# Four graph layers on one core: every engine's program reordered, PSUM banks reassigned, and the turn loop unrolled

### What is the reference?

```python
h = jnp.maximum(_layernorm(x, axis=-1), 0.0)
x = x + _L0_gnn_ref(h, adj, nodemask, L0_gnn_W, L0_gnn_b)      # relu(dis (A+I) dis (h W^T + b)) * mask
h = jnp.maximum(_layernorm(x, axis=-1), 0.0)
x = x + _L1_gnn_ref(h, adj, L1_gnn_W, L1_gnn_b, L1_gnn_alpha)  # (dis A dis + alpha I) h W^T + b
h = jnp.maximum(_layernorm(x, axis=-1), 0.0)
x = x + _L2_gnn_ref(h, adj, ...)   # conv 1 and 17 taps; exp(-dist) * adj times relu(h W^T + b); GRU over both
h = jnp.maximum(_layernorm(x, axis=-1), 0.0)
x = x + _L3_gnn_ref(h, adj, L3_gnn_W, L3_gnn_a)                # 4 attention heads, masked softmax by adj > 0
return x
```

### What does the change do?

The loop over pairs of turns is unrolled for every engine, and the branches for a register as graph number go. Each engine's `turn` gets another order, with the turn's start moved: TensorE's turn now begins with `do_nmp`. Each PSUM bank now serves several stages, and waits on whoever read the bank last replace those of the three groups. The mathematical operations are the same. The first weight transposes come ahead of the first adjacency transposes. Cut to its core:

```diff
-        LIGHT, HEAVY, LAST = 0, 2, 5
-        GRU_BANK = (HEAVY, HEAVY + 1, HEAVY + 2, HEAVY)
-        HEAD_BANK = (LAST + 2, LAST + 1, LAST, LAST + 2)
+        A_BANK = (7, 1, 6, 1)
+        H_BANK = (7, 4, 0, 7)
+        LIN_BANK = (5, 4, 6)
+        AGG_BANK = (1, 0)
+        S_BANK, CONV1_BANK = 3, 7
+        ODD_BANK, EVEN_BANK = 0, 5
+        DIST_BANK = (7, 3, 1, 6)
+        NMP_BANK = 7
+        GRU_BANK = (3, 6, 4, 0)
+        HX_BANK = (4, 6)
+        EI_BANK, GUARD_BANK, MEAN_BANK = 2, 7, 3
+        ROW_BANK = (2, 0, 3, 2)
+        ALL_BANK = (4, 2)
+        HEAD_BANK = (5, 7, 4, 6)
...
-            for g in range(FIRST, LOOP):
-                turn(g, g // 2, g % 2)
-            with eng.Fori(0, (LOOP_END - LOOP) // 2, 1) as k:
-                turn(2 * k + LOOP, k + LOOP // 2, 0)
-                turn(2 * k + LOOP + 1, k + LOOP // 2, 1)
-            for g in range(LOOP_END, END):
-                turn(g, g // 2, g % 2)
+            for g in range(FIRST, END):
+                turn(g)
...
             def do_ei(q):
-                pe.wait_ge(hx_ok, 2 * q + 1)
-                pe.matmul(bank(C1), w_ei[:, :], hT[3][:, :], start=True, stop=True, skip_group_check=True
+                pe.wait_ge(hT_ok[3], q + 1)
+                pe.wait_ge(bf_ok, 2 * q)
...
             def do_guard(q):
-                pe.wait_ge(hx_ok, 2 * q + 2)
                 pe.wait_ge(mxd_ok, q + 1)
+                if there(q + 1):
+                    pe.wait_ge(ker_ok, 4 * q + 5)
```

TensorE's turn, from the hx stage on and at the first turns:

```diff
+            def turn(g):
                 if first(g + 2):
                     turn_weights(0)
+                if there(g - 1):
+                    do_nmp(g - 1)
...
+                if there(g - 1):
+                    do_hx(g - 1, 0)
+                if there(g):
+                    do_dist(g, 1)
+                    do_conv2(g, range(12, 13))
+                if there(g - 1):
+                    do_ei(g - 1)
+                    do_hx(g - 1, 1)
+                if there(g):
+                    do_conv2(g, range(13, 14))
+                    do_conv2(g, range(14, 15))
+                    do_dist(g, 2)
+                    do_conv2(g, range(15, 19))
+                    do_dist(g, 3)
+                if there(g - 1):
+                    do_guard(g - 1)
```

ScalarE's and VectorE's turns, the parts around the guard, and VectorE's masks:

```diff
+                if there(g):
+                    exps(g, 0)
+                    relu_msg(g)
+                    exps(g, 1)
                 if there(g - 1):
                     take_ei(g - 1)
+                    take_hx(g - 1, 0)
+                    take_hx(g - 1, 1)
+                if there(g + 1):
+                    norm(1, g + 1)
+                if there(g):
+                    exps(g, 2)
...
+                if there(g):
+                    shift(2, g)
+                if first(g):
+                    weights_lo(2)
                 if there(g - 1):
                     mix(g - 1)
+                if there(g - 2):
+                    masks(g - 2, 1)
+                    masks(g - 2, 2)
...
+                if there(g + 2):
+                    variance(0, g + 2)
+                if there(g - 1):
+                    local_max(g - 1)
+                    spread_max(g - 1)
                 if there(g + 2):
                     degrees(g + 2)
```

More of the change, by code:

```diff
@@ L417, in _, with next_graph @@
             load(br_b[rows, D:4 * D], b_hh.partition_broadcast(3))
[L419 to L429, removed]
+            def next_graph(q):
+                sp.wait_ge(a_turned, 4 * q)
+                sp.wait_ge(rowsum_ok, q)
+                fetch(q, q % 2)
             def store(q):
-                done = value(q + 1)
-                sp.wait_ge(set_pool, 1)
-                sp.wait_ge(o_ok, done)
+                sp.wait_ge(o_ok, q + 1)
                 sp.dma_start(out_v[q], o_sb[:, :, :]).then_inc(stored, 16)
-            def turn(g, b):
+            def turn(g):
+                if there(g - 3):
+                    store(g - 3)
                 if there(g + 2) and past(g + 2):
[L439 to L449, removed]
+                    next_graph(g + 2)
+            run(turn)
             sp.wait_ge(stored, 16 * GRAPHS)
@@ L587, in light_a, with turn @@
                 norm(0, q)
-            def turn(g, half, b):
+            def turn(g):
+                if first(g + 2):
+                    norm_powers()
+                if there(g):
+                    residual1(g)
+                if there(g - 2):
+                    third_part(g - 2)
+                if there(g):
+                    norm(2, g)
+                if there(g + 1):
+                    dis_pow(g + 1)
+                if there(g - 1):
+                    residual2(g - 1)
+                if there(g - 3):
+                    finish(g - 3)
                 if there(g + 1):
@@ L611, in turn, with norm @@
                 if there(g - 2):
-                    fallback(g - 2, b)
-                if there(g + 1):
-                    residual1(g + 1)
+                    fallback(g - 2)
+                if there(g):
+                    kernel_adj(g, 2)
+                    kernel_adj(g, 3)
                 if there(g - 1):
[L616 to L628, removed]
+                    weigh_f(g - 1)
+            run(turn)
         @block.scalar
         def _(act):
-            def norm(i, q, src):
+            def norm(i, q):
+                src = (x_in[q % 2], x1, x2[q % 2], x3[q % 2])[i]
                 act.wait_ge(ln_nm_ok[i], q + 1)
@@ L724, in take_n @@
                 act.wait_ge(gru, 4 * q)
-                act.activation(n_hi[:, :], bank(HEAVY), ACT.Copy).then_inc(n_hi_ok, 1)
+                act.activation(n_hi[:, :], bank(NMP_BANK), ACT.Copy).then_inc(n_hi_ok, 1)
             def relu_conv(q):
@@ L810, in set_up_done, with turn @@
                 act.wait_ge(set_dve, SET_DVE)
-            def turn(g, half, b):
-                if there(g + 1):
-                    take_aT(g + 1, 1 - b, 1)
+            def turn(g):
+                if there(g - 1):
+                    relu_conv(g - 1)
+                    take_n(g - 1)
+                if there(g - 2):
+                    take_rows(g - 2, 0)
+                if there(g + 1):
+                    norm(0, g + 1)
+                if there(g - 2):
+                    first_part(g - 2)
+                if there(g - 1):
+                    gates(g - 1, 0)
+                if first(g):
+                    weights_hi(2)
+                if there(g - 2):
+                    second_part(g - 2)
+                if there(g - 1):
+                    gates(g - 1, 1)
+                    gates(g - 1, 2)
+                    gates(g - 1, 3)
+                    new_gate(g - 1)
+                if there(g - 2):
+                    take_mean(g - 2)
+                if there(g + 1):
+                    take_aT(g + 1, 0)
+                if there(g - 2):
+                    take_rows(g - 2, 1)
+                if there(g + 1):
+                    take_aT(g + 1, 1)
@@ L821, in turn @@
                 if there(g + 1):
[L822 to L825, removed]
+                    take_aT(g + 1, 2)
+                if first(g + 1):
+                    weights_hi(0)
                 if there(g - 2):
+                    take_head(g - 2, 1)
                     take_all(g - 2, 0)
                 if there(g + 1):
-                    take_hT(0, g + 1, LIGHT, lin0)
+                    take_aT(g + 1, 3)
@@ L830, in turn @@
+                if first(g):
+                    set_up_done()
                 if there(g):
-                    take_h2_hi(g)
-                    take_hT(2, g, HEAVY + 1, msg_lin)
+                    square_s(g)
+                    take_c1(g)
+                if first(g + 1):
+                    weights_hi(1)
                 if there(g - 2):
@@ L877, in turn @@
                     exp_e(g - 1)
[L878 to L891, removed]
-                if there(g - 1):
-                    take_rows(g - 1, 1)
-                    second_part(g - 1)
-                if first(g + 1):
-                    weights_hi(2)
-                    set_up_done()
-                if there(g):
-                    gates(g, 1)
-                if there(g + 2):
-                    take_aT(g + 2, b, 0)
-                    norm(0, g + 2, x_in[b])
-                if there(g):
-                    gates(g, 2)
-                    gates(g, 3)
-            run(act, turn)
+            run(turn)
         @block.tensor
@@ new lines, in turn_a @@
+                if j == 1:
+                    if there(q - 2):
+                        pe.wait_ge(ker_ok, 4 * q - 5)
+                    elif past(q):
+                        pe.wait_ge(y0_ok, q)
+                if j == 2:
+                    if there(q - 2):
+                        pe.wait_ge(q2_ok, 4 * q - 6)
+                    elif past(q):
+                        pe.wait_ge(aT_ok, 4 * q - 1)
+                    if first(q - 1):
+                        pe.wait_ge(set_dve, 10)
+                if j == 3:
```

(253 more changed lines are left out.)

535 lines of the change are left out of this document (212 added, 323 removed).

### What did one profiled run look like?

The page is one execution under the profiler, slowest core; times in us unless marked ns, Lnnn a source line. Parts: engine busy times, 40 slices in busy tenths (PEclk is TensorE's granted clock), DMA queues, the critical chain, the costliest instruction groups (busy, mean ns, idle before and its releaser), DMA issues. The chain is left out here.

```text
span 975.6 us, 23283 instructions
## 1 busy us (share of the span) xinstructions
PE 838.8 (86%) x8296; PEld 747.7 (77%) x8296; DVE 795.5 (82%) x1852; ACT 476.8 (49%) x1012; POOL 405.9 (42%) x333
## 2 busy tenths in 40 slices
PE   3689899898989899798888988798987989898844
PEld 2678789797888788697877977688886878887634
DVE  3846698898979898798887898698977989797976
ACT  2254646373645546374553646355363655536330
POOL 3224343455454452445343444544424444433433
PEclk9789999899989999899998999899997999989977
DMA  6010101020201002020200202001020200000000
GB/s 195 12 54 2 54 1 56 1 67 1 67 2 38 30 2 68 1 67 1 68 2 2 66 2 68 2 23 45 2 68 2 67 1 13 2 1 14 11 1 23
DMA packets 29139, 29.30 MB, mean 30 GB/s; under 512 B 2302, under 2 KB 20682, under 8 KB 28874
## 3 DMA queue, kind: packets, MB, share of 16 engines
q1 hardware_dynamic: 29002, 27.58, 9.3%
HBM read 23.38 MB, written 4.19 MB: 28 GB/s over the span
## 5 line engine op out<-in xcount | busy, mean ns | idle before, releaser
L1657 DVE SCALAR_TENSOR_TENSOR S<-nei,hx,adj_on 128x512 bf16<-128x512 f32 x256 | 206.4, 867 | 2.5 <-PE psum L1182 1.9
L494 POOL TENSOR_TENSOR ln_rs<-ln_ve,half_pow 128x4 f32<-128x4 f32 x64 | 86.2, 1347 | 108.6 <-DVE ln_ve L1405 98.2
L989 PEld LDWEIGHTS psum<-g,aT 128*128 128x128 f32 x1024 | 121.1, 194 | 10.0 <-issue 7.7
L989 PE MATMUL psum<-g,aT 128*128 128x128 f32 x1024 | 121.5, 278 | 1.4 <-DVE g L1462 1.4
L1182 PE MATMUL psum<-gp,S 128*128 128x66 bf16 x3072 | 104.7, 194 | 7.1 <-DVE S L1657 7.0
L1182 PEld LDWEIGHTS psum<-gp,S 128*128 128x128 bf16 x3072 | 100.7, 98 | 12.8 <-issue 9.9
L555 POOL TENSOR_TENSOR gp<-gf,gp 128x1056 bf16<-128x1056 f32 x16 | 36.2, 2264 | 136.0 <-ACT gp L786 136.0
L950 PE MATMUL psum<-c_hi,w_hi 128*128 128x258 f32 (+1 forms) x272 | 89.0, 327 | 0.0
L951 PE MATMUL psum<-c_lo,w_hi 128*128 128x258 f32 (+1 forms) x272 | 76.7, 282 | 0.0
L952 PE MATMUL psum<-c_hi,w_lo 128*128 128x258 f32 (+1 forms) x272 | 76.5, 281 | 0.0
L736 ACT ACTIVATE rz<-psum 128x256 f32<-128x256 f32 x64 | 24.4, 381 | 102.4 <-PE psum L1091 102.4
(11 more groups left out here) (235 smaller groups left out, 2348.0 us busy)
## 6 DMA issues: line engine op xcount, KB each, us to landing
a_nat<-in_adj_dram SPq DMA_DIRECT2D x16, 1024.0 KB, 5.6
x_in<-in_x_dram SPq DMA_DIRECT2D x16, 256.0 KB, 6.2
out_dram<-fm SPq DMA_DIRECT2D x16, 256.0 KB, 2.4
ker_kadj<-in_L_gnn_conv_w_dram SPq DMA_DIRECT2D x1, 1088.0 KB
rz<-in_L_gnn_w_ih_dram SPq DMA_DIRECT2D x1, 384.0 KB
gf<-in_L_gnn_w_hh_dram SPq DMA_DIRECT2D x1, 192.0 KB
q<-in_L_gnn_W_dram SPq DMA_DIRECT2D x2, 64.0 KB, 5.0
aB<-in_L_gnn_a_dram SPq DMA_DIRECT2D x1, 128.0 KB
```

The source lines that it names most:

```text
L494: pool.tensor_tensor(ln_rs[i][:, :], ln_ve[i][:, :], half_pow[:, 0:T], ALU.pow).then_inc(ln_rs_ok[i], 1)
L989: ins = pe.matmul(bank(at)[:, t * P:(t + 1) * P], aT[b][:, j, t * P:(t + 1) * P], g[:, j, :], start=(j == 0), stop=(j == T - 1), skip_grou ...
L1657: ins = dve.scalar_tensor_tensor(out=S[i % 2][:, j, :], in0=nei[:, i, :], scalar=hx[:, j, D + i:D + i + 1], in1=adj_on[b][:, j, :], op0=AL ...
```

### How fast was the old version?

| | |
|---|---|
| time, median of 3 | 973.84 us (972.66 to 975.5) |
| profiled execution | 977.41 us, span 975.6 us |
| TensorE matmul busy | 838.8 us (86%) |
| TensorE weight load busy | 747.7 us (77%) |
| VectorE busy | 795.5 us (82%) |
| ScalarE busy | 476.8 us (49%) |
| GpSimd busy | 405.9 us (42%) |
| mean granted TensorE clock | 0.94 |

### What was expected?

TensorE was taken to set the pace, busy 50.8 of 60 us, with VectorE close behind at 47.4. The terms -18 - 41 + 15 + 12 = -32 us gave about 942 us, range 915 to 972.

### Did it help?

Run time went down by 9.0%.

The changed kernel takes 886.75 us (median of 4, 884.51 to 889.9) where the kernel before takes 974.22 us in the same measurement: ratio 0.9102, 95% interval 0.9081 to 0.9124. That is 87.5 us faster.

The account below looks back on a forecast made before the run.

Parts of the forecast that it names:

- The pace: Steady stretch: TensorE sets it, busy 50.8 of 60 us, VectorE close behind at 47.4; guards come every 54.6 us.
- The loop's jump back: TensorE's four issue stops where the loop jumps: writing it out saves 13.7 us plus 4 x 1.1 of slow clock, 18 us.
- The wait for the maximum: TensorE's sixteen waits for mxd: a shorter chain removes about two thirds of 62 us, slow clock included, 41 us.
- New bank waits: Waits on the new PSUM banks create stops of their own, costing some 15 us.
- A longer start: First weight transposes, needing the scaled weights, stand ahead of the first adjacency transposes: some 12 us more.
- The clock: Behind TensorE's 16 + 4 stops matmuls take 0.42 instead of 0.28 us: 1.1 us each, about 22 us.
- The forecast's way to a slower kernel: VectorE holds masks behind gates and mix; heads 1 to 3 stop TensorE 4 us a graph: about 990 us; slower 0.14.

### Why the change gained 87 us and the forecast said 32

The main cause is that TensorE, which takes its matmuls in order, hardly stops any more. Between the first and the last guard (the matmuls that broadcast layer 3's per-head maximum, once a graph) its idle time went from 84.4 to 16.0 us, and that needs three things together. Each was measured by taking it from the changed kernel (887 us) alone: with the per-head maximum formed late again it took 934.1 us, with the waits of shared PSUM banks at the distances and GRU tiles put back 942.0 us, with the loop put back 897.1 us. By the ratios that is 43, 57 and 10 us, together more than the 87.5 us, so the parts are not independent.

**The pace.** The forecast said that TensorE sets it and VectorE follows close behind. This was right: after the change TensorE is busy 712.9 and VectorE 672.0 of 728.9 us between the first and last guards, 98% and 92%.

**The loop's jump back, forecast 18 us.** Near in size for the old order: the old kernel with only the loop written out took 952.4 instead of 976.5 us, 22 us by the ratios. Each of the four jumps came right behind the guard and its own stop of 2.98 us, and around these double stops the granted clock stood at 0.50 for 7 to 10 us, up to 3.6 of them idle, where the forecast had 3.2. In the new order the jump costs 10 us, so the term depends on what stands around it.

**The wait for the maximum, forecast 41 us.** The 41 us were two thirds of 44 us of waits and 18 us of slow clock. In the trace nearly the whole wait went, from 44.1 to 2.0 us, so two thirds was too little; in time, putting the maximum late in the new order cost 43 us, which is the size forecast. But it isn't a gain of the early maximum alone. The same move in the old order with the loop written out gave 14 us: 34.8 us of waits for the maximum left, and 26.1 us turned up as a wait for layer 1's transposed activations, because ScalarE had queued that copy behind an exponential that waits for VectorE. With the copy moved ahead the kernel took 931.7 us, another 6 us less, and the wait moved on to the message's relu (15.9 us) and to the bank of a GRU tile (11.5 us). So the forecast came near the right number without the condition that makes it hold, and that is luck.

**New bank waits, forecast to cost 15 us.** This is the main step that failed, with its sign: hardly any stops of their own came, and +15 us stands against -15.8, 31 us of difference. TensorE's waits between the guards other than for the maximum and the jump fell instead of rising, from 29.6 us (the sum of the other listed waits) to 13.8 us, and of these 13.8 only 1.8 us stand where one stage waits for another stage's reader of a bank that they did not share before. These are the lines before (a GRU tile behind the gates of another) and after (the rows of layer 3's head 1 behind the gates):

```profile
PE psum L1100 <- DVE q L1570: 3.3, 4, 0.8
```

```profile
PE psum L1245 <- DVE q L1686: 1.8, 2, 0.9
```

The fall isn't the banks' doing alone: with only the loop written out in the old kernel these waits were 22.2 us already. Nor did the old banks cost much there: 3.3 us at the GRU tile, 7.4 us at the adjacency's transposes and layer 0's behind the copies from their bank (gone with the loop alone), and none at the four distances, each of which waits for the exponential of the one before in a common bank. What the new banks do is let the new order run: with only the old waits at the distances and GRU tiles put back into it, 45.1 us of stops came and the time rose by 57 us. In the old order, too, such a wait grew as the other stops went, to 11.5 us at the GRU tile. No run gave the old order the new banks alone. The Trainium skill's page "Perfetto Trace Analysis", section "Matmuls", says that independent matmul groups should rotate through PSUM banks so that reading one overlaps the next one's matmuls; the put-back waits agree.

**A longer start, forecast to cost 12 us.** Also failed. TensorE does wait 10.6 us once for the scaled weights ahead of its transposes, where it waited 5.9 us for weights before. But before the first guard its idle time grew by 4.3 us only, from 33.2 to 37.5 (by 7.3 us without the first guard's own stop, 2.98 us before and none after), and its busy time fell from 90.2 to 83.2 us, with the granted clock at 0.93 instead of 0.90. So the first guard came at 120.7 us instead of 123.4. No run took that part alone, so its own price stays open.

**The clock, forecast as 1.1 us behind each of 20 stops.** The sum came out nearly right by luck, as two errors cancel: fewer slow stretches than stops, and longer ones. Before the change the granted clock fell to 0.50 in 11 stretches between the first and the last guard, of 3 to 10 us each, and in none behind the guards at 232, 341, 570 and 799 us, though each of these had stopped TensorE for 2.98 us. With the late maximum in the new order, 16 stops of up to 3.1 us came with 17.4 us more busy time, 1.1 us a stop on average, but with seven slow stretches up to 880 us and one more at the last guard. From all causes 21.0 us of the middle's gain is busy time of matmuls at a clock that went from 0.96 to 1.00.

Without the two wrong terms, 15 and 12 us, the sum would have been 59 us and the time 915; with the stops for the maximum and their clock taken in full (62 instead of 41 us) 894. Of the rest the trace shows more than is needed: 15.8 us of other waits between the guards gone (29.6 to 13.8), 2.7 us in the start and 0.8 in the drain.

The forecast's way to a slower kernel, VectorE forming the masks S of heads 1 and 2 only behind the GRU's gates so that TensorE stops there, didn't come: TensorE's waits for S went from 7.0 to 5.1 us.

### What carries over to other kernels?

When an in-order engine stops at one place in every turn, ask what it would meet next if it didn't: taking 34.8 us of waits from the one stop gave 14 us, and the same move was worth 43 us once ScalarE's queue and the PSUM banks had been rearranged as well. A trace shows what a shared PSUM bank costs in the present order and not in the next one: the waits that showed 3.3 us in the old order cost 57 us in the new one. So before forecasting, look in the new order at how many producers in a row would wait for the reader of one bank. A new order can be judged by taking one of its parts back at a time; here the parts came to 110 us where the whole gave 87.5, and the excess tells how far they need each other.

### What did the hardware show beside this?

A VectorE operation on 128 x 4 elements, the spreading of the maximum, takes 0.23 us at its shortest and 1.09 us, the median before, while a GpSimd product runs; all eleven guards looked at in the kernel before show the two side by side. One of them:

```profile
453.46 1.26 POOL L528 TENSOR_TENSOR ker_kadj<-ker_kadj,aT 128x512 f32<-128x512 f32 x1 [1.21 <-ACT ker_kadj L720]
453.65 1.09 DVE L1610 TENSOR_SCALAR mxd<-ident,mx 128x4 f32<-128x4 f32 x1
```

Both end at 454.7. In the new order the median is 0.231 us, in the chain that TensorE waits for. (The masks' mean fell too, from 867 to 787 ns; no run shows why.) The spreading, a tensor_scalar, fits the Trainium skill's page "SBUF — State Buffer", section "Who interferes with whom", which has VectorE's tensor_scalar in some modes and GpSimd exclude each other for a whole instruction; no run here took the GpSimd product away to prove it.

TensorE's clock drops behind some stops and not behind others of the same length. In the kernel before, 14 of the 16 guards stop TensorE for 2.98 us each. These are the stretches behind two of them, at 231.98 and 454.89 us, which begin equally long after the guard, in the same order of work (stretch, then the busy times; the clock is the third number from the end):

```profile
232.89:236.09 3.20, 3.20 (x31) 3.20 (x30) 3.10 (x18) 1.26 (x3) 1.59 (x2) 1.00 0.00 0
455.80:459.00 3.20, 3.20 (x18) 3.20 (x16) 3.10 (x18) 1.37 (x3) 1.59 (x2) 0.50 0.00 0
```

The second is at the lower of the two levels, 1.2 GHz, and holds 18 matmul records in 3.2 us where the first, at 2.4 GHz, holds 31. Where the stops were many but mostly shorter, clock was hardly lost: the old order with both moves (message waits up to 1.2 us, GRU waits up to 0.8, though 2.6 for layer 2's split activations, h_lo) and the new order with the put-back waits (up to 2.4 us) both had a mean clock of 0.974 in their profiled executions (0.963 to 0.974 over all of them), against 0.976 in the changed kernel (0.972 to 0.979) and 0.954 in the new order with the late maximum.
